# Token stage: attention's layer normalisation on ScalarE instead of GpSimd

### What is the reference?

```python
def _ln_t(v, eps=1e-5):                       # over the 96 channels of a token
    m = jnp.mean(v, axis=-1, keepdims=True)
    s = jnp.var(v, axis=-1, keepdims=True)
    return (v - m) / jnp.sqrt(s + eps)

def attention(x, Wqkv, bqkv, Wff, bff):       # 6 heads, no softmax
    q, k, v = heads(x @ Wqkv + bqkv)
    attn = jnp.einsum('bhnd,bhmd->bhnm', q, k) * D ** (-0.5)
    return merge(jnp.einsum('bhnm,bhmd->bhnd', attn, v)) @ Wff + bff

def ffn(x, W1, b1, W2, b2):                   # operands quantised to fp8 e5m2, sums to fp16
    return _qlinear(jax.nn.relu(_qlinear(x, W1, b1)), W2, b2)

t = tokens(x)                                 # (4, 4096, 96)
for block in (L2, L3):
    t = t + attention(_ln_t(t))
    t = t + ffn(_ln_t(t))
```

### What was edited?

The function that normalises for attention moves from GpSimd's list to ScalarE's, where it follows the copy of the transposed chunk. In place of (x - mean) * r it computes x * r + (-mean * r) by an activation with a scale and a bias per partition. The bias is made by one new VectorE instruction per chunk, which stands first in VectorE's step and waits for Exp. GpSimd keeps the addition of the second bias, the residual addition and two thirds of the cast of the hidden layer.

```diff
--- before.py
+++ after.py
@@ -1435,6 +1435,7 @@
         mv = sb("mv", [P, 4, 2 * TT, 2])
         lg = sb("lg", [P, 2, 2 * TT])
         r = sb("r", [P, 4, 2 * TT])
+        minus_mr = sb("minus_mr", [P, 4, TT])
         hn = sb("hn", [P, HN_RING, TT, CH + 1])
         hn_t = sb("hn_t", [CH + 1, HT_RING, N])
         xn = sb("xn", [P, 2, TT, CH])
@@ -1458,7 +1459,7 @@
         fc2_ps = pb("fc2_ps", [P, N])
 
         names = ("ident_in weights_in ready0 in_ready in_copied w_t w_done bias8 bias_done "
-                 "a_stats f_stats a_pre f_pre log_ready exp_done a_normed at_ready ht_copied gram_ready gram_copied yk_ready yk_copied "
+                 "a_stats f_stats a_pre f_pre log_ready exp_done mr_ready a_normed at_ready ht_copied gram_ready gram_copied yk_ready yk_copied "
                  "vk_ready vk_masked p1_ready p1_copied m_ready m_copied att_w_ready att_ready att_added "
                  "f_normed ft_ready x8_ready fc1_ready y1_ready a1_ready h8_act h8_pool fc2_ready y2_ready z2_ready tok_done "
                  "out_ready out_copied fc1_go fc2_go x8_go h8_go h8_go_act").split()
@@ -1708,6 +1709,18 @@
                 act.wait_ge(S["f_normed"], BEGUN + max(s - 4 - LEAD, 0))
                 fn(r[:, (s - 1) % 4, part], lg[:, s % 2, part], ACT.Exp, scale=-0.5).then_inc(S["exp_done"], 1)
 
+            def normalise(k):
+
+                slot = k % 4
+                act.wait_ge(S["mr_ready"], BEGUN + k + 1)
+                act.wait_ge(S["gram_ready"], BEGUN + max(k - HN_RING + 1, 0))
+                act.wait_ge(S["at_ready"], BEGUN + max(k - HN_RING + 1, 0))
+                tiles = at(k)
+                for i in range(TT):
+                    last = fn(hn[:, k % HN_RING, i, 0:CH], tiles[:, i, :], ACT.Identity, scale=r[:, slot, i:i + 1],
+                              bias=minus_mr[:, slot, i:i + 1])
+                last.then_inc(S["a_normed"], 1)
+
             def copy_ht(k):
                 act.wait_ge(S["at_ready"], BEGUN + k + 1)
                 act.wait_ge(S["att_ready"], BEGUN + max(k - HT_RING + 1, 0))
@@ -1768,6 +1781,7 @@
                 if live(s - 1) or live(f - 1): rstd(s)
                 if live(s - 3): copy_ht(s - 3)
                 if n is not None: copy_keys(n)
+                if live(s - 1): normalise(s - 1)
                 for i in (2 * s + 2, 2 * s + 3):
                     if i < IN_CHUNKS: input_chunk(i)
                 if s in (TURN - 2, TURN - 1): prepare(s - TURN + 2)
@@ -1810,6 +1824,14 @@
                               ALU.subtract, ALU.mult)
                 last.then_inc(S["f_normed"], 1)
 
+            def mean_times_rstd(k):
+
+                slot = k % 4
+                dve.wait_ge(S["exp_done"], BEGUN + k + 1)
+                dve.wait_ge(S["a_normed"], BEGUN + max(k - 3, 0))
+                nc.vector.scalar_tensor_tensor(minus_mr[:, slot, :], mv[:, slot, 0:TT, 0], -1.0, r[:, slot, 0:TT],
+                                               ALU.mult, ALU.mult).then_inc(S["mr_ready"], 1)
+
             def add_attention(k):
                 dve.wait_ge(S["att_ready"], BEGUN + k + 1)
                 tiles = at(k).rearrange("p i c -> p (i c)")
@@ -1840,6 +1862,7 @@
             for s in range(LAST_STEP):
                 n, f = turn(s), s - LEAD
                 if s == TURN - 1: prepare()
+                if live(s - 1): mean_times_rstd(s - 1)
                 if live(f - 5): bias_relu(f - 5)
                 if live(f - 1): normalise(f - 1)
                 if live(f):
@@ -1862,22 +1885,12 @@
                 if live(s):
                     dve.wait_ge(S["a_pre"], BEGUN + s + 1)
                     dve.wait_ge(S["a_normed"], BEGUN + max(s - 3, 0))
+                    dve.wait_ge(S["mr_ready"], BEGUN + max(s - 3, 0))
                     whole(s, 0, "a_stats")
                 if n is not None: add_bias(n)
 
         @block.gpsimd
         def _(pool):
-            def normalise(k):
-                slot = k % 4
-                pool.wait_ge(S["exp_done"], BEGUN + k + 1)
-                pool.wait_ge(S["gram_ready"], BEGUN + max(k - HN_RING + 1, 0))
-                pool.wait_ge(S["at_ready"], BEGUN + max(k - HN_RING + 1, 0))
-                tiles = at(k)
-                for i in range(TT):
-                    last = nc.gpsimd.tensor_scalar(hn[:, k % HN_RING, i, 0:CH], tiles[:, i, :], mv[:, slot, i, 0:1], r[:, slot, i:i + 1],
-                                                   ALU.subtract, ALU.mult)
-                last.then_inc(S["a_normed"], 1)
-
             def quantise_hidden(k):
                 pool.wait_ge(S["a1_ready"], BEGUN + k + 1)
                 pool.wait_ge(S["fc2_ready"], BEGUN + max(k - 1, 0))
@@ -1896,10 +1909,8 @@
                 tiles = at(k)
                 nc.gpsimd.tensor_tensor(tiles, tiles, z2[:, k % 2, :, :], ALU.add).then_inc(S["tok_done"], 1)
 
-            pool.wait_ge(S["ready0"], BEGUN + 1)
             for s in range(LAST_STEP):
                 f = s - LEAD
-                if live(s - 1): normalise(s - 1)
                 if live(f - 7):
                     second(f - 7)
                     add_ffn(f - 7)
```

### Where does the old version spend its time?

The page is one execution under the profiler, slowest core; times in us unless marked ns, Lnnn a source line. Parts: engine busy times, 40 slices in busy tenths (PEclk is TensorE's granted clock), DMA queues, the critical chain, the costliest instruction groups (busy, mean ns, idle before and its releaser), DMA issues. The chain is left out here.

```text
span 3860.2 us, 47798 instructions
## 1 busy us (share of the span) xinstructions
PE 3348.4 (87%) x11093; PEld 1462.1 (38%) x11093; DVE 3111.4 (81%) x4521; ACT 2219.4 (57%) x3542; POOL 3046.7 (79%) x1670
## 2 busy tenths in 40 slices
PE   6999999899899998999899999999974699977776
PEld 1333333333333333333333333333331363446665
DVE  3999999999999999999999999999994302229996
ACT  4556666655655565666655665556641207866676
POOL 3999999999999998999999999999991000038995
PEclk8999999999999999999999999999997898989998
DMA  4666777766766676777766767667776662330001
GB/s 140 206 215 212 217 216 218 226 209 220 224 212 218 206 221 199 217 217 217 223 216 215 220 213 218 207 215 216 214 224 146 164 146 81 86 99 4 2 26 42
DMA packets 245460, 693.61 MB, mean 180 GB/s; under 512 B 119830, under 2 KB 120920, under 8 KB 193656
## 3 DMA queue, kind: packets, MB, share of 16 engines
q1 hardware_dynamic: 245208, 691.11, 59.7%
HBM read 648.73 MB, written 42.29 MB: 179 GB/s over the span
## 5 line engine op out<-in xcount | busy, mean ns | idle before, releaser
L905 POOL TENSOR_TENSOR m_c_sb<-m_hs,m_c_sb 128x1024 f32<-128x1024 f32 x768 | 1795.3, 2355 | 113.1 <-DVE m_hs L808 73.6
L492 PE MATMUL m_y_ps<-m_c_sb,m_ident 128*128 128x512 f32 x3072 | 1564.7, 616 | 0.0
L808 DVE TENSOR_TENSOR_SCAN m_hs<-m_da,m_carry,m_b_ps 128x512 f32<-128x512 f32 x896 | 1112.4, 1264 | 0.0
L492 PEld LDWEIGHTS m_y_ps<-m_c_sb,m_ident 128*128 128x128 f32 x3072 | 587.8, 197 | 700.9 <-issue 625.6
L808 DVE TENSOR_TENSOR_SCAN m_hs<-m_b_ps,m_carry,m_inflow 128x512 f32<-128x512 f32 x640 | 808.5, 1263 | 0.0
L874 POOL TENSOR_TENSOR m_inflow<-m_du,m_inflow 128x1024 f32<-128x1024 f32 x320 | 754.5, 2358 | 25.6 <-DMA m_inflow<-bc_rows 22.9
L677 ACT ACTIVATE m_b_ps<-m_delta,m_scan_w 128x512 f32<-128x512 f32 x640 | 437.2, 686 | 565.0 <-DVE m_hs L808 564.9
L793 DVE TENSOR_TENSOR m_b_ps<-m_du,m_b_ps 128x512 f32<-128x512 f32 x896 | 608.7, 679 | 145.9 <-PE m_b_ps L506 141.3
L677 ACT ACTIVATE m_da<-m_delta,m_scan_w 128x512 f32<-128x512 f32 x896 | 619.1, 708 | 1.4 <-DVE m_delta L740 0.2
L1877 POOL TENSOR_SCALAR t_hn<-t_tok,t_mv,t_r 128x96 f32<-128x96 f32 x256 | 181.8, 722 | 544.9 <-ACT t_r L1709 544.9
L506 PE MATMUL m_b_ps<-m_b_parts,m_sel 96*128 96x512 bf16 x896 | 351.6, 394 | 190.4 <-DVE m_hs L808 183.2
(11 more groups left out here) (179 smaller groups left out, 4003.4 us busy)
## 6 DMA issues: line engine op xcount, KB each, us to landing
m_c_sb<-bc_rows SPq DMA_DIRECT2D x256, 1024.0 KB, 4.7
m_c_sb<-bc_rows SPq DMA_DIRECT2D x256, 512.0 KB, 6.3
m_inflow<-bc_rows SPq DMA_DIRECT2D x192, 512.0 KB, 5.7
m_inflow<-bc_rows SPq DMA_DIRECT2D x256, 256.0 KB, 7.2
seq<-m_xr SPq DMA_DIRECT2D x32, 384.0 KB, 8.5
c_band<-band_dram SPq DMA_DIRECT2D x96, 112.0 KB, 3.2
m_xa<-in_x SPq DMA_DIRECT2D x16, 384.0 KB, 6.4
m_xr<-in_x SPq DMA_DIRECT2D x16, 384.0 KB, 5.7
```

Of the source, the lines that this page charges most:

```text
L492: last = mm(y_ps[:], ident[:], c_sb[:, QUAD * (q % C_RING) + slot, :], start=False, stop=(s == QUADS_T - 1 and slot == QUAD - 1))
L808: nc.vector.tensor_tensor_scan(hs[:, u % RING, :], factor, inflow_of, carry[:, u:u + 1], ALU.mult, ALU.add).then_inc(h_ready, 1)
L905: nc.gpsimd.tensor_tensor(c_sb[:, slot + i:slot + i + 2, :], hs[:, u % RING:u % RING + 2, :], c_sb[:, slot + i:slot + i + 2, :], ALU.mult) ...
```

### How long did it take before?

| | |
|---|---|
| time, median of 3 runs | 3862.71 us (3859.74 to 3871.88) |
| profiled execution: time, span | 3861.94 us, 3860.2 us |
| busy over the span: TensorE, VectorE, GpSimd, ScalarE | 87%, 81%, 79%, 57% |
| token stage | about 3430 us to the end |
| busy in its 3600 to 3650 us: TensorE, VectorE, ScalarE, GpSimd | 39.38, 48.24, 33.30, 49.30 us of 50 |
| granted TensorE clock there, share of full speed | 0.90 |

### Faster or slower?

The kernel now needs 1.0% more time.

| | before | after |
|---|---|---|
| time, median of 6 runs each | 3865.89 us (3858.74 to 3876.63) | 3908.85 us (3891.64 to 3918.61) |
| ratio | | 1.0102, 95% interval 1.0078 to 1.0126 |
| profiled execution: time, span | 3861.94, 3860.2 us | 3910.71, 3908.2 us |

The kernel became 1.0% slower. The forecast was 3843 us.

A forecast was written before the change was run, and what follows sets the result against it. VectorE was to replace GpSimd as bound: 0.54 + 0.1 + 0.12 + 3.45 + 1.1 = 5.3 us a step, 0.5 us less; 47 steps give 23 us, less a few for TensorE: 3843 us, range 3828 to 3863.

The forecast's parts named there:

- the activations fit, because ScalarE waited 2.21 us in a step: Token stage, ScalarE: four added instructions, about 1.2 us in all, still fit into its 2.21 us wait for VectorE.
- The price of the activations: ScalarE's four instructions of 128x96: estimated 0.36 us each, about 1.2 us in all with some overlap.
- VectorE becomes the bound, at 5.3 us a step: Token stage: VectorE's work sums to 5.3 us a step, 0.5 us less than before.
- The wait for Exp at the head: VectorE's step start: Ln and Exp no longer covered by the ReLU, 0.54 us, plus some 0.1 us of hand-over.
- the new instruction: Start of VectorE's step: an instruction that needs the square root's inverse, estimated at 0.12 us.
- the ReLU: VectorE's three ReLU instructions: 1.0 to 1.2 us with GpSimd half idle; 2.26 us in the old step.
- about 47 steps go at one pace: Token stage, about 3499 to 3770 us: about 47 steps at GpSimd's pace; 0.5 us less each gives 23 us.
- the start and the drain change little: Start and drain, outside the 47 steps: should change little.
- The way to the slower side: VectorE's ReLU still meets GpSimd, keeps 2.26 us; loop 6.5 us, kernel about 3895 us; slower overall had chance 0.11.

### Why was the prediction wrong?

The forecast was 3843 us, a gain of about 20 us; the kernel lost 1.0% (3908.85 us against 3865.89). A step below is one round of the token stage's pipeline, from one Exp on ScalarE to the next. The main cause: the four activations take 1.43 us on ScalarE, and they were put into its list ahead of work that TensorE waits for, so that ScalarE and TensorE, one after the other, became the bound. With the activations moved to the end of ScalarE's step, and GpSimd's additions kept from running beside VectorE's normalising, the same instructions cost almost nothing: 3872.95 us. Of the 36.9 us by which the token stage had grown in the traces (389.00 to 425.90 us from its first to its last Exp), 32.2 came back. The added wait without the move gave 3901.46 us, and the move without the wait 3931.6.

- **That the activations fit, because ScalarE waited 2.21 us in a step.** This step of the forecast failed. The idle time was there, but ScalarE works through its list in order, and the idle time lay at the end of the step, before Ln, while the new work was put near its beginning. Everything behind it came 1.43 us later: the copy of the second product, the quantising, the copy of the hidden layer. TensorE waits for the last of these before it overwrites the hidden layer, its transposes stand behind that product, and ScalarE's next copy waits for the transposes. That loop measures 5.59 us in the changed kernel, of which 1.43 us are the new activations. The forecast had a step of 5.3 us; with the activations at the end of the list, and the added wait, a step took 5.05.
- **The price of the activations** was put at 1.2 us. It was 1.43: 457 ns each, 0.36 us from start to start. Between the two rows used for the estimate, the one with 8 columns and the one with 256, each had one operand per partition, and the new activation has two, scale and bias. The Trainium skill's page "ScalarE: Activation LUTs", section "What ACT_TABLE_LOAD costs", gives 186 ns, 93 ns for each such operand and 0.833 ns per column; for 96 columns that is an estimate of 452 ns by that page. The trace agrees with its 457 ns. This miss is small beside the first.
- **That VectorE becomes the bound, at 5.3 us a step.** It was not: in the changed kernel VectorE waited 1.11 us in an undisturbed step for ScalarE's Exp. Its parts were judged well. The wait for Exp at the head was 0.61 us, the new instruction 0.16 (0.12 had been estimated), the ReLU 0.88 us in place of 2.26, now that GpSimd's addition and cast no longer run beside it (1.1 had been assumed). With VectorE doing just this and GpSimd normalising from the new bias, a step took 5.10 us and the kernel 3846.29 us; that is near the forecast, but not by its path, since there GpSimd kept the work.
- **That about 47 steps go at one pace, and that the start and the drain change little.** This was the second step that failed. In the long middle of 32 steps, the 24 ordinary ones take 135.5 us before and 135.0 after. The eight at the turns between images, where the small matrices of attention are made, grow from 48.8 to 64.3 us. Before, such a step was hidden: GpSimd, busy for 181.82 of the middle's 184.33 us, set the average pace of 5.79 us from one turn to the next (46.3 us for eight steps), and the other engines, faster in between, caught up. After, the loop that the turn lengthens is itself the bound, and nothing is caught up. The fill at the start loses 11.4 us, the steps that also copy output 6.1 us (6.07 us each in place of 5.82, and a turn among them), and the first eleven steps 6.1 us: there ScalarE is simply full, 35.22 us busy of 36.90. Only the drain changed little, by -1.6 us.
- **The way to the slower side** that the forecast named, the ReLU still running beside GpSimd's additions and cast and the kernel at 3895 us, did not happen in the changed kernel; that 3895 lies near the measured time is chance. Such a collision is real, though. When the activations alone were moved to the end of the step, GpSimd's additions started together with VectorE's normalising, whose four instructions took 3.04 us in place of 1.04, and the kernel took 3931.6 us. The Trainium skill's page "SBUF — State Buffer", section "Who interferes with whom", says that VectorE and GpSimd share a pair of SBUF ports, and that a tensor_scalar of VectorE can need it, in which case one of the two blocks. The trace agrees as far as the 3.04 us go; which engine held the port it doesn't show. Not every instruction of GpSimd does this here: beside GpSimd's own tensor_scalar, in the kernel before, VectorE's took 319 ns in the median (208 of them), and 326 with GpSimd idle (16).

One thing is not separated. TensorE is inside the loop, so a lower granted clock goes with a longer step: in the changed kernel one step at 0.79 took 6.75 us and the next, at 1.00, 5.49. The first steps of the four turns took 7.98 to 8.39 us at 0.80 to 0.83, and 7.39 at 1.00, so of the 7.7 us that these four steps lost an estimated 2.6, their excess over 7.39, goes with the clock. The second steps of the turns, which lost as much, never ran at 1.00, and their share isn't known. The fill ran at a granted clock of 0.80 after the change, with TensorE idle for 11.8 of 48.56 us, and at 0.95 before, idle for 7.6 of 37.15 us; how much of the 11.4 us is the clock and how much the waits, no run here tells.

The amount of work matters at that place too: one activation in place of the four, with three of the four scales and biases left out, brought the kernel to 3872.21 us.

### What carries over to other kernels?

Idle time of an engine in the profile is not room for new work until it is known where in the engine's order it lies: follow what stands behind the new instruction, who waits for that, and whether the way leads back to the same engine. Add up that loop, not only the engines' work. A bound that runs evenly (here GpSimd) also hides uneven steps, so when it is taken away the uneven ones have to be counted one by one; and work that is moved shifts what starts beside it, so look for the pair of instructions that will now meet.

### What did the runs show of the hardware?

GpSimd's tensor_scalar on 128x96 f32 took 692 ns in the median (682 at least) with subtract and multiply, from mean and inverse root, and 449 ns (414 at least) with multiply and add, from scale and bias. A busy VectorE isn't what makes the difference: where no VectorE instruction ran at the same time, the one took 692 ns in the median (26 of them) and the other 417 (15 of them). Four of them took 1.94 us in place of 2.9, which is the likely reason why the kernel in which GpSimd normalised from VectorE's bias, at 3846.29 us, beat the one before.

What slows VectorE depends on the GpSimd instruction beside it. In the kernel before, the ReLU on 128x512 f16 took 346 ns in the median with GpSimd idle, 348 beside GpSimd's tensor_scalar alone, and 1066 where it overlapped both GpSimd's residual addition and its cast.

ScalarE's activation with scale and bias per partition took 457 ns for 96 columns and 697 ns for 384.
